# Head scores of a graph-attention layer: one 512-column product a unit, head scores in a PSUM bank of their own

## The diff under test

In the scatter stage the four chunks of a unit go through A2 in one product of 512 columns, and the four units of a batch go to four groups of 32 PSUM partitions (before, the four chunks had these and the four units shared them, in 16 products of 128 columns). The bias and the leaky ReLU of a batch are then over 512 columns instead of 128, in place in one tile. The sum over heads takes four products of four columns each instead of one of 16, and the copy of the scores is two copies a body of eight units. The raw head scores have a whole PSUM bank of their own, so the one-hot of a unit no longer waits for ScalarE to have read the heads. The turned edges have one PSUM bank instead of two in the scoring part: each half is turned after ScalarE has copied the half before. Ahead of the scores, the bank of the ids and sums takes the place of the second one. `heads` and `sum_heads` stay in use behind the scatter stage.

```diff
         def batch_heads(pe, o, i, k):
 
             pe.wait_ge(o.mid_ready, i * o.units + k + 1)
-            for n in range(k // BATCH * BATCH, k + 1):
-                last = heads(pe, o, i, n)
+            first = k // BATCH * BATCH
+            if past_unit(o, i, first - 1):
+                pe.wait_ge(o.raised_ready, batch_at(o, i, k))
+            for n in range(first, k + 1):
+                m = n - first
+                last = pe.matmul(o.ps_s[m * COLS:(m + 1) * COLS, :], a2_at[:, 0, :],
+                                 o.mid[:, n % o.mid.shape[1], :, :].rearrange("p c e -> p (c e)"), start=True, stop=True,
+                                 skip_group_check=True)
             return last
+
+        def batch_sums(pe, o, i, k):
+
+            at = k // BATCH * BATCH * UNIT
+            pe.wait_ge(o.kept_ready, batch_at(o, i, k) + 1)
+            for c in range(UNIT):
+                last = pe.matmul(o.ps_sum[:, P + at + c * BATCH:P + at + (c + 1) * BATCH], o.kept[:, c * P:(c + 1) * P],
+                                 same_edge[:, 0:BATCH], start=False, stop=True, skip_group_check=True)
+            return last
+
+        def take_batch(dve, o, i, k):
+
+            n, at = batch_size(o, i, k), k // BATCH * BATCH * UNIT
+            return nc.vector.tensor_copy(score[:, bass.ds(i * (o.units * UNIT) + (o.first * UNIT + at), n * UNIT)].rearrange("p (m c) -> p m c", c=UNIT),
+                                         o.ps_sum[:, P + at:P + at + BATCH * UNIT].rearrange("p (c m) -> p m c", m=BATCH)[:, 0:n, :])
...
             act.wait_ge(o.s_ready, heads_count(o, i, k))
             if past_unit(o, i, first - 1):
-                act.wait_ge(o.kept_ready, batch_at(o, i, k))
-            nc.scalar.activation(o.raised[:], o.ps_s[:, 0:P], ACT.Identity, bias=b2_at[:, 0:1]).then_inc(o.raised_ready, 1)
+                if o.inside:
+                    act.wait_ge(o.sum_made, sum_count(o, i, first - 1))
+                else:
+                    act.wait_ge(o.kept_ready, batch_at(o, i, k))
+            nc.scalar.activation(o.raised[:], o.ps_s[:, 0:o.raised.shape[1]], ACT.Identity, bias=b2_at[:, 0:1]).then_inc(o.raised_ready, 1)
...
             dve.wait_ge(o.raised_ready, batch_at(o, i, k) + 1)
-            if past_unit(o, i, first - 1):
+            if not o.inside and past_unit(o, i, first - 1):
                 dve.wait_ge(o.sum_made, sum_count(o, i, first - 1))
...
-                nc.vector.tensor_copy(score[:, at], o.ps_sum[:, P:P + w]).then_inc(o.scored, 1)
+                for k in range(0, units_left(o, i), BATCH):
+                    op = take_batch(dve, o, i, k)
+                op.then_inc(o.scored, 1)
...
             dve.wait_ge(o.lo_spread, spread_count(o, i, k))
-            if o.inside and past_unit(o, i, k - 2) and ended(o, i, k - 2):
-                dve.wait_ge(o.raised_ready, batch_at(o, *ended(o, i, k - 2)) + 1)
...
-            share = tmp("share", [P, SEG, PER])
+            raised0 = tmp("raised0", [P, UNIT * P])
+            share = raised0[:].rearrange("p (g j) -> p g j", j=PER)
...
-            ps_e = psum("ps_e", [P, 2, HALF, P])
+            ps_e = psum("ps_e", [P, HALF, P])
...
-            ps_s0 = ps_ls[:, 2 * P:]
+            ps_s0 = psum("ps_s0", [P, 512])
...
-                       raised=tmp("raised0", [P, P]), kept=tmp("kept0", [P, P]),
+                       raised=raised0, kept=raised0,
...
-                       ps_z=psum("ps_z0", [P, 1, UNIT, P]), ps_s=ps_s0, ps_sum=ps_s0,
+                       ps_z=psum("ps_z0", [P, 1, UNIT, P]), ps_s=ps_s0, ps_sum=ps_ls[:, 2 * P:],
...
+            def turned_bank(s, b):
+
+                return ps_ls[:].rearrange("p (k e) -> p k e", k=HALF) if b and before_scores(s) else ps_e
...
-                        if at_least(s, 1):
-                            pe.wait_ge(feats_ready, s * 2 + (b - 1))
+                        if before_scores(s):
+                            if at_least(s, 1):
+                                pe.wait_ge(feats_ready, s * 2 + (b - 1))
+                        else:
+                            pe.wait_ge(feats_ready, s * 2 + b)
                         for k in range(HALF):
-                            last = pe.transpose(ps_e[:, b, k, :], edges[:, u, b * HALF + k, :], ident[:])
+                            last = pe.transpose(turned_bank(s, b)[:, k, :], edges[:, u, b * HALF + k, :], ident[:])
...
                         if ended(o, i, k - 2):
-                            sum_heads(pe, o, *ended(o, i, k - 2))
+                            batch_sums(pe, o, *ended(o, i, k - 2))
```

More of the change, by code:

```diff
@@ L978, in row_bank @@
                     return ps_row[:, k % 2, :, :]
-                return (o.ps_z[:, 0, :, :].rearrange("p c e -> p (c e)") if k == 2 else ps_ls[:]).rearrange("p (j f) -> p j f", j=2)
+                return (o.ps_z[:, 0, :, :].rearrange("p c e -> p (c e)") if k == 2 else ps_s0[:]).rearrange("p (j f) -> p j f", j=2)
             def early_at(s):
@@ L1388, in _ @@
                         one_by_one(START - UNROLL, START, step)
-                        pe.wait_ge(row_done, START * HALF)
                         spread_lo(pe, o, 0, 0).then_inc(unit_made, 1)
@@ L1392, in _ @@
                         batch_heads(pe, o, LAST_BODY, END).then_inc(unit_made, 1)
-                        sum_heads(pe, o, LAST_BODY, END).then_inc(unit_made, 1)
+                        batch_sums(pe, o, LAST_BODY, END).then_inc(unit_made, 1)
                 @block.scalar
@@ L1398, in copy_feats @@
                         wait_turned(act, s, b)
-                        nc.scalar.activation(mixed[:, u % 2, HALF * b:HALF * (b + 1), :], ps_e[:, b, :, :], ACT.Copy).then_inc(feats_ready, 1)
+                        nc.scalar.activation(mixed[:, u % 2, HALF * b:HALF * (b + 1), :], turned_bank(s, b)[:, :, :], ACT.Copy).then_inc(feats_ready, 1)
                     def copy_rows(s, u, k):
```

## The program it belongs to

```
h = maximum(layernorm(x), 0)                       # 12500 nodes x 128
q, k, v = h @ Wq + bq, h @ Wk + bk, h @ Wv + bv;   eh = edge_attr @ We + be      # 412500 edges
hmid = leaky_relu(concat([q[src], k[dst], eh]) @ A1 + b1, 0.2)                    # edges x 128
scores = leaky_relu(hmid @ A2 + b2, 0.2)                                          # edges x 8 heads
w = softmax(scores.mean(-1), axis=0)                                              # over all edges
out = segment_sum(w[:, None] * v[dst], src)
y = (h @ Wn + bn) + out
result = x + gamma * layernorm(y) + beta
```

## The kernel as it stood

| what | value |
|---|---|
| median of three runs | 5453.02 us (5449.91 to 5457.38) |
| the profiled execution | 5457.36 us, span 5455.6 us |
| busy share of the span | TensorE 86%, VectorE 76%, GpSimd 59%, ScalarE 51% |
| granted TensorE clock, mean | 0.975 of full speed |
| `low<-ps_z` (L820), ScalarE, 128x512 f32 | 604 ns |
| `mid<-low,ps_z` (L848), VectorE, 128x512 f32 | 683 ns |
| the scatter, GpSimd (L1259) x3224 | 965 ns each, 3110.8 us busy |

### Its profile

How to read it: one execution, slowest core, us unless ns; L and a number is a source line. 1 busy time by engine, 2 the same in 40 slices (tenths; PEclk the granted TensorE clock), 3 DMA queues, 4 the chain that set the end, 5 groups by cost and what they waited for, 6 DMA issues and landing times. The chain is left out here.

```text
span 5455.6 us, 147533 instructions
## 1 busy us (share of the span) xinstructions
PE 4701.3 (86%) x37648; PEld 3846.2 (71%) x38041; DVE 4137.9 (76%) x11137; ACT 2758.4 (51%) x6463; POOL 3202.6 (59%) x3406
## 2 busy tenths in 40 slices
PE   7988887888888887898999989988888799888998
PEld 3877776666666665677777777766666577788888
DVE  7655555777777776788777787777777688899998
ACT  5333333444444444555555555555454433677777
POOL 3677777777777777777777777776666500000000
PEclk9999998999999999999999999999999999999999
DMA  6788857888888876777877887777777688999998
GB/s 207 185 253 255 254 186 223 266 262 267 263 261 268 243 210 203 229 236 238 245 237 237 241 243 236 242 241 222 209 222 212 182 216 220 257 259 259 264 266 233
DMA packets 1964923, 1289.45 MB, mean 236 GB/s; under 512 B 638970, under 2 KB 1857185, under 8 KB 1964700
## 3 DMA queue, kind: packets, MB, share of 16 engines
q1 hardware_dynamic: 1780245, 838.11, 59.1%
q0 software_dynamic: 154752, 435.99, 21.5%
q10 hardware_dynamic: 29704, 12.84, 0.8%
HBM read 716.22 MB, written 570.23 MB: 236 GB/s over the span
## 5 line engine op out<-in xcount | busy, mean ns | idle before, releaser
L1259 POOL DMA_INDIRECT slots<-rows,slot_i x3224 | 3110.8, 965 | 1091.2 <-issue 890.4
L1321 PE MATMUL ps_row<-win,mixed 128*128 128x256 f32 x5840 | 1471.0, 396 | 241.4 <-ACT rows L1410 235.5
L1321 PEld LDWEIGHTS ps_row<-win,mixed 128*128 128x128 f32 x5840 | 1072.4, 196 | 416.0 <-ACT rows L1410 289.1
L1410 ACT ACTIVATE rows<-ps_row 128x512 f32<-128x512 f32 x1460 | 884.0, 605 | 220.6 <-PE ps_row L1321 219.9
L820 ACT ACTIVATE low<-ps_z 128x512 f32<-128x512 f32 x882 | 532.9, 604 | 720.6 <-PE ps_z L752 524.5
L1407 ACT ACTIVATE rows<-lo_all 128x8 f32 (+1 forms) x403 | 87.0, 216 | 1286.9 <-DMA slots<-rows,slot_i 1273.9
L848 DVE TENSOR_TENSOR mid<-low,ps_z 128x512 f32<-128x512 f32 x882 | 602.7, 683 | 121.1 <-ACT low L820 89.9
L839 DVE TENSOR_SCALAR onehot<-ps_ls,part 128x512 bf16<-128x512 bf16 x686 | 330.3, 481 | 469.4 <-ACT raised L793 230.0
L752 PE MATMUL ps_z<-onehot,q_bits 128*128 128x512 bf16 x2253 | 637.9, 383 | 22.2 <-DVE onehot L839 1.7
L1289 PEld LDWEIGHTS ps_e<-ident,edges 128*128 128x128 f32 x3224 | 406.9, 143 | 291.0 <-issue 92.1
L1289 PE MATMUL ps_e<-ident,edges 128*128 128x128 f32 x3224 | 497.3, 278 | 133.2 <-ACT mixed L1399 61.0
(11 more groups left out here) (212 smaller groups left out, 7039.1 us busy)
## 6 DMA issues: line engine op xcount, KB each, us to landing
u_rows<-slots SPq DMA_DIRECT2D x1176, 258.0 KB, 3.4
edges<-edge_attr_dram SPq DMA_DIRECT2D x403, 256.0 KB
v_own<-slots SPq DMA_DIRECT2D x392, 258.0 KB, 3.8
q_bits<-qb_tab SPq DMA_DIRECT2D x882, 96.0 KB, 3.2
slots<-no_row SPq DMA_DIRECT2D x98, 528.0 KB
slots<-rows,slot_i POOLq DMA_INDIRECT x3224
early_v<-slots SPq DMA_DIRECT2D x196, 258.0 KB
slots<-no_row SPq DMA_DIRECT2D x98, 396.0 KB
```

The costliest lines, as they stand in the source:

```text
L1259: pool.indirect_dma_start(slots_tab[h], bass.IndirectOffsetOnAxis(slot_i[:, u, j:j + 1], 0), rows[:, u, j, :], None).then_inc(scattered[u] ...
L1321: last = pe.matmul(bank[:, j % 2, :], mixed[:, u % 2, j, :], win[:, u, :], start=True, stop=True)
L1410: nc.scalar.activation(rows[:, u, 2 * k:2 * k + 2, 0:2 * U0].rearrange("p j (a c) -> p j a c", a=2)[:, :, :, 0:D], row_bank(s, k).rearrang ...
```

## Timing with the edit

Run time went up by 0.58%.

| | before | after |
|---|---|---|
| median, us | 5454.86 (5449.91 to 5459.76, 8 runs) | 5485.37 (5483.49 to 5496.22, 8 runs) |
| profiled execution, us (span) | 5457.36 (5455.6) | 5483.53 (5481.8) |

The ratio is 1.0058 (95% interval 1.0047 to 1.0069): the change costs 30.5 us. The two profiled executions are 26 us apart, because that of before lies 2.5 us over its median and that of after 1.8 us under its own. Both were granted a mean TensorE clock of 0.975, so the clock is not the difference.

The account below looks back on a forecast made before the run. GpSimd was taken to bound the scatter stage to about 3700 us, then the TensorE, VectorE and ScalarE loop to 4300. There -0.6 + 0.4 + 0.65, partly hidden, about +0.25 us over 31 batches, +8 us: 5461 us, range 5425 to 5487.

Parts of the forecast that it names:

- The freed one-hot brings `mid` about 0.6 us a batch sooner: Late scatter stage: the one-hot's removed wait is 1.6 us a batch, but `mid` still waits for scaled z, gaining perhaps 0.6.
- The single bank of turned edges should cost nothing: Scoring part of the scatter stage: one bank instead of two costs nothing, since its copy is long done by then.
- The heads stay near 1.09 us a batch: Heads on TensorE: time stays near the measured 1.09 us a batch if the four column groups still overlap.
- Four products take 0.65 us more: Sums over heads on TensorE: about 1.0 us a batch instead of 0.35 us, so 0.65 us more.
- the leaky ReLU 0.4 us more: VectorE, just ahead of the next ids: 512 columns take 683 ns instead of 289 ns, about 0.4 us more.
- the discount to 0.25: Net loss per batch late in the scatter stage: -0.6 + 0.4 + 0.65, part of it hidden, about +0.25 us.
- Some 31 batches are concerned: Scatter stage from about 3700 to 4300 us: only these 31 batches lose time, +8 us in all.
- Up to about 3700 us GpSimd sets the pace: Earlier scatter stage: GpSimd issues one scatter every 1.26 us; tenths of a microsecond a group on other engines do not count.
- The prediction had used 604: Bias on ScalarE: 604 ns over 512 columns against 367 ns before, 0.24 us more a batch.

## Afterwards

### Why the prediction was right in its direction and small in its size

The forecast was 5461 us, between 5425 and 5487, with slower the likeliest; measured were 5485.4 us, 30.5 us (0.58%) over before. **Main cause:** the change adds more work to a batch of four units than the freed one-hot gives back. The leaky ReLU over 512 columns delays the next ids by 0.40 us, and the sum over heads in four products delays the next z by 0.67 us; where TensorE, VectorE and ScalarE set the pace, that makes the stage longer. Where GpSimd sets the pace, the same long leaky ReLU holds up GpSimd's scatters. With the bias and leaky ReLU cut back to 128 columns and the sums to one product, the kernel took 5439.6 us, 45.8 us less than after and 15 us less than before. These 45.8 us stand against a gain of the change of about 20 us.

- *The freed one-hot brings `mid` about 0.6 us a batch sooner, not the 1.6 us that the removed wait measured.* Right in kind. With the new banks and the old work of a batch the kernel took 5434.7 us; with the wait put back into it, 5456.1 us. Of these 21.4 us, 18.4 lie in the last 67 groups by the traces, 0.44 us for each of their 42 batches. The wait was 65 us of idle time in 700 us, of which 46 us only moved to the next thing VectorE waits for. That 0.6 us times 31 batches, as forecast, is the same 18.6 us is luck: fewer batches, more for each.
- *The single bank of turned edges should cost nothing.* Right, although the trace after shows 298 us of TensorE waiting at it. Alone in the old kernel it measured 5454.7 against 5455.1 us.
- *The heads stay near 1.09 us a batch.* Right: 1.07 us, 8 instructions in place of 32. Fewer instructions at the same number of columns through four column groups are no gain. The Trainium skill, page "TensorE: Matmul & The Clock Gate", section "Part 3: Packing small matmuls — row/col tiling", says that small tiles of the array run at the same time; the trace agrees, since 8 instructions of 608 ns each end within 1.07 us.
- *Four products take 0.65 us more, the leaky ReLU 0.4 us more, less 0.6 us for `mid`; with part of it hidden, 0.25 us a batch.* The terms add up to 0.45 us, and the last 67 groups lost 18.0 us, 0.43 us in each of their 42 batches; the discount to 0.25 was the error. Part of the costs was hidden indeed: taken off one by one, the sums gave 0.47 to 0.50 us a batch and the bias with the leaky ReLU 0.33 to 0.36. But the gain came out smaller as well, 0.44 us, so the net did not shrink. The bias, 0.32 us longer on ScalarE, was left out of the sum; no run separates it from the leaky ReLU.
- *Some 31 batches are concerned.* The second mis-sized term. The forecast counted batches only from about 3700 us on, where GpSimd no longer sets the pace (group 348 in the trace before, at 3689 us). But the units come faster from group 336 on, and from there to group 348 the ring of rows holds a lead that a slower loop uses up sooner. The traces show it: after's distance to before stays at 8.0 to 8.5 us from group 336 to 348 and is 14.1 us at group 354, the loss of the 11 batches since group 336 coming out at once. So all 42 batches count: the undiscounted 0.45 us times 42 is 19 us, against the 18.0 measured.
- *Up to about 3700 us GpSimd sets the pace, and nothing that TensorE, VectorE or ScalarE lose by some tenths of a microsecond a group counts.* This step failed. GpSimd set the pace there indeed, but between groups 76 and 336 it lost 8.7 us against before, because its own instructions got longer: 119 scatters over 1.0 us instead of 77, 9.0 us more in all, 8.1 of them with scatters that start inside the leaky ReLU. With bias and leaky ReLU over 128 columns it was 58 scatters, and 10 us less were lost in these groups than in the kernel after.

  The cut took ScalarE's bias along, but the trace after tells the two apart: 78 scatters that start inside the bias take 0.96 us, those that start early in the leaky ReLU up to 1.48 us, and a held scatter ends 0.83 us after the leaky ReLU does. A VectorE instruction of the same length with one operand in PSUM holds none of 265; the leaky ReLU reads both of its operands from SBUF. The Trainium skill, page "SBUF — State Buffer", section "Who interferes with whom", states that a VectorE instruction with two SBUF inputs contends with a GpSimd instruction that reads SBUF. By that rule the scatter, which reads its slots from SBUF, would be held while the leaky ReLU lasts; the trace agrees, with 0.50 us in the case shown. No run gives the leaky ReLU itself an operand in PSUM, so that the port is the reason rests on this comparison of instructions.

So the account in medians, from the kernel before: new banks with the freed one-hot -20.5 us; 512-column heads, a second score copy and their waits +4.9 us, not clear of noise; 512-column bias and leaky ReLU +31.8 us (5471.3 against 5439.6 us, both with one product in the sums); four products in the sums +14.0 us (5485.4 against 5471.3). Each step starts from the kernel of the step before, so that they add up to the measured difference proves nothing by itself. Taken off in the other order the last two are 25.0 and 20.8 us: the two costs are not independent, and only their sum, 45.8 us, is firm. The upper bound of the range held by 2 us, and that was luck: the reasoning had put at nothing the 8 us before group 336, and had counted fewer batches at a smaller cost than the runs show.

### What to carry to other kernels

A wait that is removed is worth the time by which the next result comes earlier, not its length; look for the second wait right behind it. Work that is packed to save instructions must be priced behind the packed step too: here 16 products became 4 at the same 1.07 us, and their output, four times as wide, cost more at every later step. And an engine that sets the pace and waits for nobody can still be slowed by another engine's instructions: compare its mean and its longest instructions (here 965 and 970 ns of 3224 scatters), not only its waits.

### What the runs showed of the hardware

- Four fp32 products with 128x128 weights and only 4 moving columns took 1.01 us, one with 16 columns 0.35 us. With so few columns the eight weight loads, 0.97 us together, are the price.
- The bias over 512 columns from PSUM (an Identity with a bias tile) took 689 ns on ScalarE, where a copy of the same shape from PSUM with a factor takes 599 to 604 ns. The prediction had used 604.
- Indirect scatters took 0.96 us, and up to 1.48 us when they began under a VectorE instruction with two fp32 operands in SBUF; they then ended 0.83 us after that instruction's end. Those that began before it, or under a VectorE instruction of the same length with one operand in PSUM, took 0.96 us.
- In the kernel before, of 77 scatters over 1.0 us 47 began inside the bf16 sum `twos<-hot` and 13 inside `fours<-twos`, which have two operands in SBUF as well: 0.12 and 0.06 us too long each on average.
